# Scan of the gated complex recurrence and half of the last layer's sum, moved to GpSimd

### What does this kernel compute?

```python
# simple recurrence
h[t] = tanh(x[t] @ Wx + b + h[t-1] @ Wh)
# complex scan, inner = 64
a2 = h @ w_a.T;  x2 = h @ w_x.T                    # pairs (re, im)
a  = complex(a2) * rsqrt(|a2|^2) * sigmoid(log |a2|^2)
xc = complex(x2) * rsqrt(|x2|^2) * |x2|^2
u  = Vinv @ shift(xc)
s[t] = a[t] * (s[t-1] + u[t])
x = x + real(V @ s + xc) @ w_out.T
# gated recurrence (three gates)
R = sigmoid(x Wxr + H Whr + ..);  Z = sigmoid(x Wxz + H Whz + ..)
H = Z * H + (1 - Z) * tanh(x Wxh + (R * H) Whh + ..);  y = H Whq + bhq
# last layer: 64 small networks of 16 inner units
s = y @ Win + bin
g[m] = sum_h relu(s[m] * W1[m,h] + b1[m,h]) * W2[m,h] + b2[m]
x = x + g @ Wout + bout
```

### What does the change do?

The scan's factors and its eight steps go from VectorE to GpSimd: per step a product, an addition into a history tile `s_hist` and, but for the last, an addition of the next input. ScalarE copies the history into `s_all` at step 3. The last layer's eight diagonal products on TensorE are replaced by a product and an addition on GpSimd for each of the eight inner pairs, four pairs per tick; for the last pair of chunks VectorE does them. The other background products of TensorE, ScalarE's and VectorE's front work and the low half of the simple recurrence's state (`rnn_rest`) are placed at other steps.

```diff
--- before.py
+++ after.py
...
+            def scan_start(c2):
+                pool.wait_ge(u_cp, c2 + 1)
+                if isinstance(c2, int) and c2 == 0:
+                    pool.tensor_copy(s_w[:, :, :], u_first[:, :, :]).then_inc(s_init, 1)
+                else:
+                    pool.wait_ge(s_s, 2 * c2)
+                    pool.tensor_tensor(s_w[:, :, :], s_hist[:, CT - 1, :, :], u_first[:, :, :],
+                                       ALU.add).then_inc(s_init, 1)
+                pool.wait_ge(s_init, c2 + 1)
+            def scan_step(c2, i):
+                at = slice(HB * i, HB * i + HB)
+                pool.tensor_tensor(m3[:, at, :, 0:2], a4[:, at, :].rearrange("p b (c k) -> p b c k", c=2),
+                                   bc(s_w[:, :, :], 2, 2), ALU.mult).then_inc(s_m, 1)
+                pool.wait_ge(s_m, CT * c2 + i + 1)
+                pool.tensor_tensor(s_hist[:, i, :, :], m3[:, at, :, 0], m3[:, at, :, 1], ALU.add).then_inc(s_red, 1)
+                if i < CT - 1:
+                    pool.wait_ge(s_red, CT * c2 + i + 1)
+                    pool.tensor_tensor(s_w[:, :, :], s_hist[:, i, :, :], m3[:, at, :, 2], ALU.add).then_inc(s_next, 1)
+                    pool.wait_ge(s_next, (CT - 1) * c2 + i + 1)
+            def scan_factors(c1):
+                pool.wait_ge(a_cp, c1 + 1)
+                pool.wait_ge(a_inv, 2 * c1 + 2)
+                pool.wait_ge(a_root, c1 + 1)
+                pool.tensor_tensor(fac_a[:, :], root[:, 0, :], inv_a[:, :], ALU.mult).then_inc(a_fac, 1)
+                pool.wait_ge(a_fac, c1 + 1)
+                pool.tensor_tensor(a4[:, :, 0:4:3], bc(ax[:, 0, 0, :], 2, 2), bc(fac_a[:, :], 2, 2),
+                                   ALU.mult).then_inc(a_a4, 1)
+                pool.tensor_tensor(a4[:, :, 2], ax[:, 0, 1, :], fac_a[:, :], ALU.mult).then_inc(a_a4, 1)
+                pool.wait_ge(a_neg, c1 + 1)
+                pool.tensor_tensor(a4[:, :, 1], ax_neg[:, :], fac_a[:, :], ALU.mult).then_inc(a_a4, 1)
+                pool.wait_ge(a_a4, 3 * c1 + 3)
+            def inner_sum(pair, kks):
+                if 0 in kks and not (isinstance(pair, int) and pair == 0):
+                    pool.wait_ge(q_mm, pair)
+                for kk in kks:
+                    pool.wait_ge(q_re, NK * pair + kk + 1)
+                    pool.tensor_tensor(g_t[:, :], relu[:, kk, :], bc(w2[:, kk], 1, 2 * CH),
+                                       ALU.mult).then_inc(g_mul, 1)
+                    pool.wait_ge(g_mul, NK * pair + kk + 1)
+                    old = bc(b2[:, 0], 1, 2 * CH) if kk == 0 else g_s[:, :]
+                    pool.tensor_tensor(g_s[:, :], g_t[:, :], old, ALU.add).then_inc(g_acc, 1)
+                    pool.wait_ge(g_acc, NK * pair + kk + 1)
+            def tick(k, par, rnn, front, scan, gru, y_, ffn, pair):
+                c1, c2 = k - 1, k - 2
+                if scan:
+                    scan_start(c2)
+                    for i in range(CT):
+                        scan_step(c2, i)
+                if ffn and par == 0 and not (isinstance(pair, int) and pair == LAST):
+                    inner_sum(pair, range(NK // 2))
+                if ffn and par == 1 and not (isinstance(pair, int) and pair == 0):
+                    inner_sum(pair - 1, range(NK // 2, NK))
+                if front:
+                    scan_factors(c1)
+            run_ticks(pool, tick)
...
-        FFN_AT = ({1: (2, 3), 2: (4, 5), 3: (6, 7)}, {5: (0,), 6: (1,)})
-        RELU_AT = ({0: (6,), 1: (7,)}, {4: (0,), 5: (1, 2), 6: (3, 4), 7: (5,)})
+        RELU_AT = ({0: (3,), 1: (4,), 4: (5,), 5: (6,), 7: (7,)}, {4: (0,), 5: (1,), 7: (2,)})
...
-            def ffn_g(pair, kks):
-                for kk in kks:
-                    half = 64 * (kk % 2)
-                    mm = pe.matmul(bank[7][half:half + 64, 0:2 * CH], w2_d[:, kk, :], relu[:, kk, :],
-                                   start=(kk < 2), stop=(kk >= NK - 2))
-                    if kk == NK - 1:
-                        mm.then_inc(g_mm, 1)
...
-                        scan_ax(odd, range(4))
+                        scan_ax(odd, range(2))
+                    if front and j == 1:
+                        scan_ax(odd, range(6, 8))
...
                     if scan and j == 3:
...
+                        if y_:
+                            pe.wait_ge(y_cp, c4 + 1)
+                        scan_y((2,))
+                    if scan and j == 4:
+                        pe.wait_ge(s_s, 2 * c2 + 2)
+                        scan_y((0,))
                     if scan and j == 5:
-                        scan_y((2,))
-                    if scan and j == 6:
-                        pe.wait_ge(x_1, c2 + 1)
-                        gate_x(0, par, c2)
-                    if front and j == 7:
+                        bias(gate(1, par), 1, True)
+                    if scan and j == 7:
+                        gate_x(2, par, c2)
+                    if front and j == 6:
...
                     if front and j == 0:
-                        scan_ax(odd, range(4, 8))
+                        scan_ax(odd, range(2, 6))
+                    if scan and j == 2:
+                        bias(gate(0, par), 0, True)
+                        bias(gate(2, par), 2, False)
                     if scan and j == 4:
-                        scan_y((0, 1))
-                    if scan and j == 6:
-                        gate_x(1, par, c2)
-                        gate_x(2, par, c2)
+                        scan_y((1,))
+                    if scan and j == 5:
+                        pe.wait_ge(x_1, c2 + 1)
+                        gate_x(0, par, c2)
                     if ffn and par == 1 and j == 3:
...
-                    if ffn:
-                        ffn_g(pair, FFN_AT[par].get(j, ()))
...
+                    if ffn and par == 0 and j == 1 and not (isinstance(pair, int) and pair == 0):
+                        result_mm(pair - 1)
+                    if ffn and par == 0 and j == 7 and isinstance(pair, int) and pair == LAST:
+                        pe.wait_ge(q_x, 2 * pair)
+                        result_mm(pair)
...
+                    if scan and j == 6:
+                        gate_x(1, par, c2)
...
-                    if front and j in (3, 4, 5):
-                        square_step(c1, j - 3)
-                    if front and j == 7:
...
+                    if scan and j == 3:
+                        act.wait_ge(s_red, CT * c2 + CT)
+                        for h in range(2):
+                            rows = slice(64 * h, 64 * h + 64)
+                            act.activation(s_all[rows, 0:2, :, HB * h:HB * h + HB],
+                                           s_hist[rows, :, :, :].rearrange("p t b c -> p c t b"),
+                                           ACT.Copy).then_inc(s_s, 1)
...
+                    if front and j == 3:
+                        act.wait_ge(a_cp, c1 + 1)
+                        act.activation(ax_neg[:, :], ax[:, 0, 1, :], ACT.Copy, scale=-1.0).then_inc(a_neg, 1)
...
                     if ffn:
                         for kk in RELU_AT[par].get(j, ()):
+                            if not (isinstance(pair, int) and pair == 0):
+                                act.wait_ge(g_acc, NK * pair - NK + kk + 1)
...
+                if half == 0 and not (isinstance(c1, int) and c1 == 0):
+                    dve.wait_ge(a_fac, c1)
...
-            def gate_factor(c1):
...
-            def a_quads(c1, part):
...
+            def rnn_rest(k, par, j):
+                dve.wait_ge(r_h16, CT * k + j + 1)
+                dve.tensor_tensor(r_lo[:, :], h_rnn[:, par, j, :], r_hi[:, :], ALU.subtract).then_inc(r_low, 1)
+            def inner_last(kk):
+                dve.wait_ge(q_re, NK * LAST + kk + 1)
+                if kk == 0:
+                    dve.wait_ge(q_mm, LAST)
+                    dve.tensor_scalar(g_s[:, :], relu[:, kk, :], w2[:, kk:kk + 1], b2[:, 0:1],
+                                      ALU.mult, ALU.add).then_inc(g_acc, 1)
                 else:
+                    dve.wait_ge(g_acc, NK * LAST + kk)
+                    dve.scalar_tensor_tensor(g_s[:, :], relu[:, kk, :], w2[:, kk:kk + 1], g_s[:, :],
+                                             ALU.mult, ALU.add).then_inc(g_acc, 1)
...
-            def scan_start(c2):
...
-            def scan_mul(c2, i):
...
-            def scan_sum(c2, i):
...
-            def scan_all(c2, h):
...
-                dve.tensor_tensor(s_all[rows, 0:2, :, HB * h:HB * h + HB], m[:, 0], m[:, 1], ALU.add).then_inc(s_s, 1)
...
+                    if rnn and not gru:
+                        rnn_rest(k, par, j)
...
+                    if front and j == 2:
+                        a_denominator(c1)
+                    if front and j in (3, 6):
+                        a_inverse(c1, j // 6)
                     if front and j == 4:
-                        a_inverse(c1, 0)
+                        rsqrt_u(c1, 2)
                     if front and j == 5:
```

(192 more changed lines are left out.)

37 lines of the change are left out of this document (4 added, 33 removed).

### What did one profiled run look like?

One profiled execution on the slowest core, in us unless ns is written; L12 is line 12 of the kernel. 1 busy time (PEld: TensorE's weight loads), 2 busy tenths in 40 slices (PEclk: granted clock), 3 DMA queues, 4 the chain that ended last, 5 costly groups with the idle time before them and its releaser, 6 DMA issues.

```text
span 499.3 us, 13266 instructions
## 1 busy us (share of the span) xinstructions
PE 431.8 (86%) x4530; PEld 317.1 (64%) x4530; DVE 348.4 (70%) x1883; ACT 248.7 (50%) x1207; POOL 70.9 (14%) x53
## 2 busy tenths in 40 slices
PE   5798989996989985888997998998998998997765
PEld 3586778884634454776676676676676776665432
DVE  4667657569422677888788788788788788788441
ACT  2323333331234655556656756755755756643534
POOL 4345655985000000000000000000000000000000
PEclk9989999999599996555555555555555555555556
DMA  8100000000000000000000000000000000000000
GB/s 232 36 2 1 3 1 1 4 1 1 2 0 1 1 1 2 2 2 2 2 1 13 1 1 12 0 0 11 0 0 11 0 0 12 1 2 13 1 0 21
DMA packets 6098, 4.98 MB, mean 10 GB/s; under 512 B 2370, under 2 KB 5380, under 8 KB 6052
## 3 DMA queue, kind: packets, MB, share of 16 engines
q1 hardware_dynamic: 5476, 4.17, 3.0%
q10 hardware_dynamic: 576, 0.21, 0.2%
HBM read 3.33 MB, written 1.05 MB: 9 GB/s over the span
## 4 chain that ended last, share of the span: by engine, by line
PE 57%; DVE 31%; ACT 6%; issue 4%; DMA 0%; DVEq 0%; ACTq 0%
PE psum L624 7%; PE psum L586 5%; PE psum L595 5%; PE psum L493 5%; PE psum L613 4%; PE psum L535 3%; PE psum L526 2%; DVE rh_hi L1266 2%; ACT g_r L834 2%; DVE rh_lo L1279 2%; DVE s_all L1255 2%; PE psum L403 2%; PE psum L711 2%; DVE hg_lo L1330 2%; DVE hg_hi L1326 2%
## 5 line engine op out<-in xcount | busy, mean ns | idle before, releaser
L592 PEld LDWEIGHTS psum<-hg_hi,w_lo 128*128 128x128 f16 x254 | 27.5, 108 | 52.7 <-DVE hg_hi L1326 47.0
L834 ACT ACTIVATE g_r<-psum 128x16 f32<-128x16 f32 x128 | 23.5, 184 | 74.1 <-PE psum L596 73.1
L592 PE MATMUL psum<-hg_hi,w_lo 128*128 128x16 f16 x254 | 43.4, 189 | 17.8 <-DVE hg_hi L1326 17.6
L1266 DVE TENSOR_TENSOR rh_hi<-g_r,hg 128x16 f16<-128x16 f32 x127 | 22.2, 175 | 31.8 <-ACT g_r L834 30.1
L624 PE MATMUL psum<-relu,w_d 128*64 128x256 f32 x128 | 43.3, 651 | 1.2 <-ACT relu L895 1.2
L854 ACT ACTIVATE add<-psum 128x16 f32<-128x16 f32 x128 | 23.9, 187 | 40.1 <-PE psum L596 37.8
L843 ACT ACTIVATE h_rnn<-psum,b_rnn 128x16 f32<-128x16 f32 x128 | 35.6, 278 | 14.8 <-PE psum L596 14.4
L595 PE MATMUL psum<-hg_lo,w_lo 128*128 128x16 f16 x254 | 36.9, 179 | 4.4
L1287 DVE TENSOR_TENSOR r_lo<-h_rnn,r_hi 128x16 f16<-128x16 f32 x128 | 22.4, 175 | 25.9 <-ACT r_hi L844 16.0
L593 PE MATMUL psum<-hg_hi,w_hi 128*128 128x16 f16 x254 | 39.6, 174 | 0.0
L299 POOL TENSOR_TENSOR kbd<-kv,kmask 128x1024 f32<-128x1024 f32 x16 | 30.8, 1927 | 49.4 <-PE psum L471 35.1
(11 more groups left out here) (213 smaller groups left out, 1350.3 us busy)
## 6 DMA issues: line engine op xcount, KB each, us to landing
out_t<-x_all SPq DMA_DIRECT2D x8, 128.0 KB, 1.9
x_all<-in_x SPq DMA_DIRECT2D x3, 256.0 KB, 5.9
w_ff<-in_w_ff SPq DMA_DIRECT2D x1, 512.0 KB, 5.6
w_rec<-in_w_rec SPq DMA_DIRECT2D x1, 256.0 KB, 4.8
w_qkv<-in_w_qkv SPq DMA_DIRECT2D x1, 192.0 KB, 2.5
x_all<-in_x SPq DMA_DIRECT2D x1, 192.0 KB, 4.0
c_w<-in_c_w SPq DMA_DIRECT2D x1, 192.0 KB, 5.5
w_gx<-in_w_gx SPq DMA_DIRECT2D x1, 192.0 KB
```

What stands on the lines that cost most here:

```text
L592: pe.matmul(ps, w_lo[:, w, :], hi, start=False, stop=False, skip_group_check=True)
L834: act.activation(g_r[:, :], gate(0, odd)[:, cols], ACT.Sigmoid).then_inc(g_rs, 1)
```

### What were the times without the change?

| | before |
|---|---|
| device time, median of 3 runs | 502.54 us (500.5 to 503.59) |
| the profiled execution's own time | 501.09 us |
| its span | 499.3 us |
| TensorE busy | 431.8 us (86%) |
| VectorE busy | 348.4 us (70%) |
| ScalarE busy | 248.7 us (50%) |
| GpSimd busy | 70.9 us (14%), none after 140 us |
| chain that ended last, by engine | TensorE 57%, VectorE 31%, ScalarE 6%, issue 4% |
| granted TensorE clock, 140 to 180 us | 1.00 |
| granted TensorE clock, 220 to 460 us | 0.50 |

### What was expected?

Bound by the gated recurrence's engine-to-engine hand-over plus background work in its way, about 3.5 us per pair of ticks; a bit over half back, 1.0 us per tick in about 13 ticks, gives 13 us: 489 us, 478 to 502.

### Faster or slower?

The kernel now needs 3.7% more time.

The changed kernel takes 519.85 us (median, 519.07 to 521.44), the kernel before 501.52 us beside it: a ratio of 1.037, 95% interval 1.032 to 1.042. It is slower, outside the range of 478 to 502 us and on the other side.

The account below looks back on a forecast made before the run.

Parts of the forecast that it names:

- has to keep up: GpSimd beside the gated recurrence: scan 5.7 us, four inner pairs 5.8, factors 1.4, so 13 us of a tick of 18.
- The gain: Gated recurrence's ticks beside scan or last layer: background work taken out of the way, 1.0 us per tick, 13 us.
- The rival that was named: GpSimd's small operations cost 0.4 us each; ScalarE waits 1.5 us at step 3 in 16 ticks; about 513 us; no chance given.
- the line behind the estimate: GpSimd operation times from 905 ns for 384 elements and 112 ns for 16: about 0.63 us for 256, 0.11 for 16.
- the forecast counted nothing: Very end of the program: the ReLUs still come one after another, so no gain or loss was counted.

### Why was the prediction wrong?

The cause. The changed kernel took 519.85 us where 489 were forecast, because the last layer's sum on GpSimd holds up VectorE. A VectorE operation with two inputs in SBUF that began while one of GpSimd's 256-element two-input operations (0.63 and 0.74 us) ran did not finish until GpSimd's had: `hg`, `hg_lo`, `rh` and `rsq` took 0.58 to 0.72 us in place of 0.17 to 0.29, and the gated recurrence is a chain of such operations. With the sum left out and its operations replaced by one-element operations and memsets that take as long together, with the same waits, the kernel took 484.77 us: the long two-input operations cost 35.1 us. Eight such operations per tick added to the kernel before, on tiles that no other engine touches and with nobody waiting for them, took it from 500.24 to 539.77 us.

The Trainium skill's page "SBUF — State Buffer", section "Who interferes with whom", states this: a VectorE instruction with two SBUF inputs contends with a GpSimd instruction that reads SBUF, not with one that only writes it. By its section "SBUF: two separate sides", whoever starts first has the shared ports for the whole instruction. The traces agree: VectorE's operations that began behind GpSimd's ended 0.03 to 0.16 us after it, and those that began within 0.02 us of it were not held. Between 220 and 460 us the two-input `rsq` took 504 ns in the mean with the sum on GpSimd and 290 ns with the memsets, and the one-input reciprocal 345 ns with the sum (347 before).

The step that failed. The prediction asked of GpSimd only whether it "has to keep up", summed its own operations to 13 us of a tick of 18 and took them as free for the others. The missing term is what they cost VectorE: about 34 us in the ticks, more than twice all that was to be gained. No row of the kernel before had GpSimd beside the gated recurrence, since it was idle after 140 us, but the first layer of the same trace had it beside VectorE, and showed the hold. GpSimd's 1.93 us operation, then two of VectorE's:

```profile
38.02 1.93 POOL L305 TENSOR_TENSOR vtb<-kv,kmask 128x1024 f32<-128x1024 f32 x1
```

```profile
38.62 0.28 DVE L992 SCALAR_TENSOR_TENSOR dd<-psum,two_i 128x128 f32<-128x128 f32 x1
38.82 1.68 DVE L966 TENSOR_TENSOR prod<-x_all,cond 128x512 f32<-128x512 f32 x1
```

`prod`, with both inputs in SBUF, took 1.68 us and ended 0.55 us after GpSimd's operation; at 13.97 us, with GpSimd idle, the same operation took 0.69 us.

What held. The gain was put at 13 us, 1.0 us in each of 13 ticks. With the sum's operations replaced by memsets the ticks of the gated recurrence give back 15.0 us together, so that term was right, if somewhat small: 0.94 us in each of 16 ticks. (Scan and last layer run together in 13 ticks, but one or the other runs in all 16.) Its reading, that the scan on VectorE and the last layer's products on TensorE lie in the steps' way, fits, though the moved background work is part of the 15.0 and wasn't tried alone. The last layer's products seem to weigh more: with the scan on GpSimd, but the products on TensorE in the better of two placings, the kernel took 497.63 us beside 499.94, which leaves 2.3 us of the 15. What a better placing would leave isn't shown.

The rival that was named, that GpSimd's small operations cost 0.4 us each and ScalarE waits for the scan, did not come. They were dearer than estimated (0.22 to 0.25 us and 0.08 us between them, about 0.92 us per scan step in place of 0.7). The lower end of the line behind the estimate was a memset, which has no input, and the scan's operations have two. The scan took 7.3 us in place of 5.7, yet ScalarE's copy did not wait for it: the scan ended at 306.79 us and the copy began at 310.44, and with the memsets in the sum's place, where no step was held up, 1.9 us still lay between them. So the rival's time of 513 us lies nearer to the measured one than the forecast does, but by another mechanism.

The accounts close. Between first and last tanh of the gated recurrence the kernel before took 296.76 us and the changed one 316.00. The work moved away from TensorE and VectorE is worth -15.0 us, the held-up VectorE +34.3 us, together +19.2 (before rounding). Ahead of it the changed kernel gained 2.1 us (first tanh at 187.59 us, 189.68 before), and behind it lost 1.85 (14.71 us from the last tanh to the end, 12.86 before), where the forecast counted nothing; with these it is the 19.0 us between the spans. The 1.85 us are not VectorE's hold, since with the memsets the end took 14.7 us too. The 2.1 us may be chance: in the two runs with the products on TensorE, whose code is the same up to there, the first tanh came at 189.08 and 184.73 us.

What stays open. Whether the sum on GpSimd pays in another form, with one input per operation or in shorter pieces, wasn't tried. Nor was the sum alone moved, with the scan left on VectorE. The scan's short operations seem to hold VectorE up a little too, which no run tests by itself: with the memsets `hg_lo` took 191 ns in the mean between 220 and 460 us, 175 before.

### What carries over to other kernels?

An idle GpSimd isn't free room beside a busy VectorE. Here its two-input operations held up VectorE's two-input operations that began behind them for as long as they ran. So price work given to it by the length of each of its operations against the latency chain on VectorE, and not only by whether GpSimd keeps up. Short operations did little harm here (the scan's, 0.22 to 0.25 us, left ticks at 17.6 us), long ones beside a recurrence did a lot. Before moving work, look in the trace you have for any stage where both engines run: here the first layer held the price, 1.68 us for an operation of 0.69. To test for it cheaply, put operations that nobody waits for on GpSimd, or memsets in place of its reads, and see whether the time moves.

### What did the runs show of the hardware?

- The hold goes both ways. In the kernel before with added reads, GpSimd's first operation started at 320.46 us, 0.04 us after VectorE's two-input `rsq_u`, and took 0.72 us; the same operation at 322.16 us took 0.61 us. In the changed kernel the sum's product took 0.61 us in all 14 cases that began with no two-input operation of VectorE under way, and 0.61 to 0.73 us in the 42 others. VectorE's operations are short here, so GpSimd lost about 0.1 us where VectorE lost up to 0.55 us.
- GpSimd's two-input operations have a floor: in the mean 1 element took 203 or 212 ns, 16 took 219, 32 took 249, 64 took 319 and 256 took 630 or 742. With nothing of VectorE's in the way, 256 elements took 0.61 us where the second input is a column spread over the row or the same tile again, and 0.72 us where two tiles are read.
- A two-input operation of VectorE with one input in PSUM wasn't held: `dd`, which began at 38.62 us beside GpSimd's 1.93 us operation, took the 0.28 us that it took at 13.58 us with GpSimd idle.
- A memset of GpSimd does not hold VectorE up: beside memsets of 0.46 and 0.57 us `hg` took 200 ns in the mean between 220 and 460 us, as before (199 ns).
